# A normalisation split into two halves of four token tiles, six of eight tiles on ScalarE, in the last two steps of a convolution-attention-FFN kernel

## What was changed

It acts in the third and the fourth step only. The aggregation, the square root and the reciprocal are done for tiles 0 to 3 and for tiles 4 to 7 apart. The first half's aggregation stands behind the statistics of tile 3, inside VectorE's loop over the tiles, and its reciprocal behind those of tile 5. A new small operation makes `neg_mean`, minus the mean times the reciprocal, so that ScalarE can normalise with one activation (scale and bias per partition); ScalarE does so for tiles 0 to 5, VectorE with its former instruction for tiles 6 and 7. The destination is `val` in place of `xn2`, which lies in `q_t`, still read by the attention's output products. On ScalarE the first half's rounding stands before the second half's square root; on VectorE the first residue stands before the second half's reciprocal. The first two steps' code keeps its form.

```diff
@@ -96,6 +96,7 @@
         mean_var1 = sb("mean_var1", [P, TILES, 2])
         std1 = sb("std1", [P, TILES])
         rstd1 = sb("rstd1", [P, TILES])
+        neg_mean = sb("neg_mean", [P, TILES])
         stats = sb("stats", [P, TILES, 6])
         mean_var = sb("mean_var", [P, TILES, 2])
         std = sb("std", [P, TILES])
...
@@ -243,6 +244,10 @@
                 step(b - 1, 1)
                 step(b, 0)
             step(B - 1, 1, last=True)
+
+        def halves_done(b, half):
+
+            return B - 2 + 2 * (b - (B - 2)) + half + 1
 
         def run_batches(engine, step):
 
...
@@ -472,8 +477,8 @@
                 act.wait_ge(ready, value)
                 nc.scalar.activation(dst[:], src[:, :, 1], ACT.Sqrt, bias=eps_ln[:, 0:1]).then_inc(done, 1)
 
-            def round_transposed(dst, ready, done, first, b, free=None):
-                for n in range(4):
+            def round_transposed(dst, ready, done, first, b, free=None, pieces=range(4)):
+                for n in pieces:
                     half, c = n // 2, n % 2
                     if free is not None and c == 0:
                         act.wait_ge(free[half], b * 16 + 16)
...
@@ -584,10 +589,21 @@
                     nc.scalar.activation(kv_proj[:].rearrange("p c n -> p (c n)"), ps[:, 5, :], ACT.Copy).then_inc(kvp_done, 1)
                     if ahead:
                         next_transposed(f, 0, range(4))
-                    layer_std(std, mean_var, mv2_ready, std2_ready, b + 1)
-                    if ahead:
+                    if not ahead:
+                        for half in range(2):
+                            tiles = slice(half * HT, (half + 1) * HT)
+                            act.wait_ge(mv2_ready, halves_done(b, half))
+                            nc.scalar.activation(std[:, tiles], mean_var[:, tiles, 1], ACT.Sqrt,
+                                                 bias=eps_ln[:, 0:1]).then_inc(std2_ready, 1)
+                            act.wait_ge(neg_mean_ready, halves_done(b, half) - (B - 2))
+                            for t in range(half * HT, HT + 2 * half):
+                                nc.scalar.activation(val[:, t, :], t2[:, b, t, :], ACT.Identity, bias=neg_mean[:, t:t + 1],
+                                                     scale=rstd[:, t:t + 1]).then_inc(xn2_act, 1)
+                            round_transposed(xn_hi, xn2_t_ready, xn2_hi, 4, b, pieces=range(2 * half, 2 * half + 2))
+                    else:
+                        layer_std(std, mean_var, mv2_ready, std2_ready, b + 1)
                         projection(f, 0)
-                    round_transposed(xn_hi, xn2_t_ready, xn2_hi, 4, b)
+                        round_transposed(xn_hi, xn2_t_ready, xn2_hi, 4, b)
                     if ahead:
                         projection(f, 1)
 
...
@@ -658,6 +674,28 @@
             def step(count, ins):
                 taken[count] += 1
                 ins.then_inc(count, 1)
+
+            halves = [0]
+
+            def half_step(ins):
+                halves[0] += 1
+                ins.then_inc(dve_half, 1)
+
+            def half_mean_variance(half):
+                dve.wait_ge(dve_half, halves[0])
+                nc.vector.memset(idle[:, 0:1], 0.0)
+                for t in range(half * HT, (half + 1) * HT):
+                    last = nc.vector.bn_aggr(mean_var[:, t, :], stats[:, t, :])
+                last.then_inc(mv2_ready, 1)
+
+            def half_scale(b, half):
+                tiles = slice(half * HT, (half + 1) * HT)
+                dve.wait_ge(std2_ready, halves_done(b, half))
+                recip = nc.vector.reciprocal(rstd[:, tiles], std[:, tiles])
+                half_step(recip)
+                dve.wait_ge(dve_half, halves[0])
+                nc.vector.scalar_tensor_tensor(out=neg_mean[:, tiles], in0=mean_var[:, tiles, 0], scalar=-1.0,
+                                               in1=rstd[:, tiles], op0=ALU.mult, op1=ALU.mult).then_inc(neg_mean_ready, 1)
 
             def stepped(count, b):
                 dve.wait_ge(count, b * {dve_step1: STEPS1, dve_step2: STEPS2}[count] + taken[count])
...
@@ -909,16 +947,33 @@
                         dve.wait_ge(attn_ready, b * TILES + t + 1)
                         nc.vector.tensor_tensor(t2[:, b, t, :], ps[:, 4 + t % 4, 0:C], t2[:, b, t, :], ALU.add).then_inc(t2_done, 1)
                         if t >= 1:
-                            statistics(t2, stats, t2_done, [t - 1], b)
-                    step2(statistics(t2, stats, t2_done, [TILES - 1], b))
-                    mean_variance(stats, mean_var, dve_step2, mv2_ready, b)
-                    normalize(t2, xn2, mean_var, std, rstd, dve_step2, std2_ready, xn2_ready, b)
-
-                    nc.vector.tensor_copy(mean2[:, b, :], mean_var[:, :, 0])
-                    nc.vector.tensor_copy(rstd2[:, b, :], rstd[:])
+                            last = statistics(t2, stats, t2_done, [t - 1], b)
+                        if f is None and t == HT:
+                            half_step(last)
+                            half_mean_variance(0)
+                        if f is None and t == TILES - 2:
+                            half_scale(b, 0)
+                    if f is None:
+                        half_step(statistics(t2, stats, t2_done, [TILES - 1], b))
+                        half_mean_variance(1)
+                        residues(xn_hi, xn_lo, xn2_hi, xn2_lo, 4, b, range(1))
+                        half_scale(b, 1)
+                        for t in range(TILES - 2, TILES):
+                            nc.vector.tensor_scalar(val[:, t, :], t2[:, b, t, :], mean_var[:, t, 0:1], rstd[:, t:t + 1],
+                                                    ALU.subtract, ALU.mult).then_inc(xn2_ready, HT)
+                    else:
+                        step2(statistics(t2, stats, t2_done, [TILES - 1], b))
+                        mean_variance(stats, mean_var, dve_step2, mv2_ready, b)
+                        normalize(t2, xn2, mean_var, std, rstd, dve_step2, std2_ready, xn2_ready, b)
+
+                    kept = (nc.vector.tensor_copy(mean2[:, b, :], mean_var[:, :, 0]),
+                            nc.vector.tensor_copy(rstd2[:, b, :], rstd[:]))
+                    if f is None:
+                        step2(kept[0])
+                        step2(kept[1])
                     if one:
                         statistics(t2, stats1, x1_done, range(2, 4), n)
-                    residues(xn_hi, xn_lo, xn2_hi, xn2_lo, 4, b, range(2))
+                    residues(xn_hi, xn_lo, xn2_hi, xn2_lo, 4, b, range(1 if f is None else 0, 2))
                     if one:
                         step1(statistics(t2, stats1, x1_done, range(4, TILES), n))
                     residues(xn_hi, xn_lo, xn2_hi, xn2_lo, 4, b, range(2, 4))
...
@@ -1440,7 +1495,19 @@
                     if ahead:
                         for i in range(2):
                             projection(f, i)
-                    transposes(xn2, xn2_ready, TILES, xn2_t_ready, range(4, 8), b)
+                    if ahead:
+                        transposes(xn2, xn2_ready, TILES, xn2_t_ready, range(4, 8), b)
+                    else:
+                        for n2 in range(4):
+                            half, c = n2 // 2, n2 % 2
+                            pe.wait_ge(t2_done, b * TILES + HT + n2 + 1)
+                            if c == 0:
+                                pe.wait_ge(xn2_act, 6 * (b - (B - 2)) + HT + 2 * half)
+                            if n2 == 2:
+                                pe.wait_ge(xn2_ready, b * TILES + TILES)
+                            for i in range(HT):
+                                last = tr(ps[:, 4 + n2, i * P:(i + 1) * P], val[:, half * HT + i, c * P:(c + 1) * P], ident[:])
+                            last.then_inc(xn2_t_ready, 1)
                     for i in range(4):
                         half, hc = i // 2, i % 2
                         pe.wait_ge(xn2_lo, b * 4 + 2 * half + 2)
```

More of the change, by code:

```diff
@@ L220, in hybrid_kernel @@
             "kv_masked", "kvp_ready", "kvp_done", "qt_ready", "qt_done", "attn_ready", "t2_done"])
-        (mv2_ready, std2_ready, xn2_ready, xn2_t_ready, xn2_hi, xn2_lo, gh_ready, gh_done, dve_step1, dve_step2) = map(sem, [
-            "mv2_ready", "std2_ready", "xn2_ready", "xn2_t_ready", "xn2_hi", "xn2_lo", "gh_ready", "gh_done",
+        (dve_half, neg_mean_ready, xn2_act, mv2_ready, std2_ready, xn2_ready, xn2_t_ready, xn2_hi, xn2_lo, gh_ready, gh_done, dve_step1, dve_step2) = map(sem, [
+            "dve_half", "neg_mean_ready", "xn2_act", "mv2_ready", "std2_ready", "xn2_ready", "xn2_t_ready", "xn2_hi", "xn2_lo", "gh_ready", "gh_done",
             "dve_step1", "dve_step2"])
```

## What the kernel has to compute

```python
def _ln_t(v, eps=1e-05):
    m = jnp.mean(v, axis=-1, keepdims=True)
    s = jnp.var(v, axis=-1, keepdims=True)
    return (v - m) / jnp.sqrt(s + eps)

x = _L0_conv_ref(x, ...)
t = _to_tokens(x)
t = t + _L1_attn_ref(_ln_t(t), W_qkv, W_proj, b_proj)
t = t + _L1_ffn_ref(_ln_t(t), gfc1_w, gfc1_b, ...)     # the second norm
# the start of _L1_ffn_ref, with x = _ln_t(t):
gh = jax.nn.relu(jnp.einsum('bsd,hd->bsh', x, gfc1_w) + gfc1_b)
g = (jnp.einsum('bsh,eh->bse', gh, gfc2_w) + gfc2_b).mean(axis=1)
```

## The kernel as it stood

| what | value |
|---|---|
| time, median of 3 runs | 631.63 us (627.68 to 634.34) |
| the profiled execution's own time | 631.42 us |
| its span | 629.5 us |
| TensorE (PE) busy | 576.3 us, 92% |
| VectorE (DVE) busy | 434.2 us, 69% |
| ScalarE (ACT) busy | 264.9 us, 42% |
| chain that ended last | PE 76%, DVE 9%, ACT 4%, issue 2% |

### Profiler output for the unedited kernel

One profiled execution on the slowest core, in us unless ns is written; L12 is line 12 of the kernel. 1 busy time (PEld: TensorE's weight loads), 2 busy tenths in 40 slices (PEclk: granted clock), 3 DMA queues, 4 the chain that ended last, 5 costly groups with the idle time before them and its releaser, 6 DMA issues.

```text
span 629.5 us, 10158 instructions
## 1 busy us (share of the span) xinstructions
PE 576.3 (92%) x3644; PEld 471.4 (75%) x3644; DVE 434.2 (69%) x1073; ACT 264.9 (42%) x486; POOL 110.6 (18%) x108
## 2 busy tenths in 40 slices
PE   4787999989999899997988689999999999999994
PEld 2444874868748687486866579998899999999994
DVE  3777666887668885788225636784749779778747
ACT  4166465355653557523653320001444444444441
POOL 4201400006000060000300000001715513522500
PEclk9589899999999999998998979998999999999998
DMA  5603100150000300003700077990010231132001
GB/s 175 225 2 93 58 1 2 68 207 10 0 0 0 128 23 1 0 2 133 271 2 1 1 268 241 348 344 4 1 68 15 87 100 54 46 100 97 4 33 68
DMA packets 20391, 51.58 MB, mean 82 GB/s; under 512 B 2652, under 2 KB 5375, under 8 KB 19336
## 3 DMA queue, kind: packets, MB, share of 16 engines
q1 hardware_dynamic: 19256, 50.94, 22.8%
q10 hardware_dynamic: 1104, 0.23, 0.2%
HBM read 37.53 MB, written 12.58 MB: 80 GB/s over the span
## 4 chain that ended last, share of the span: by engine, by line
PE 76%; DVE 9%; ACT 4%; issue 2%; DVEq 0%; POOL 0%; ACTq 0%
PE ps L1193 29%; PE ps L1494 14%; PE ps L1477 10%; PE ps L1436 4%; PE ps L1300 2%; PE ps L1183 2%; PE ps L1234 2%; PE ps L1221 2%; PE ps L1243 2%; PE ps L1411 1%; DVE q_t L734 1%; PE ps L1291 1%; PE ps L1368 1%; PE ps L1309 1%; DVE xn L734 1%
## 5 line engine op out<-in xcount | busy, mean ns | idle before, releaser
L1105 DVE TENSOR_TENSOR h_lo<-h_f,h_hi 128x512 fp32r<-128x512 f32 x64 | 47.8, 747 | 46.3 <-ACT h_f L619 46.2
L616 ACT ACTIVATE h_hi<-ps,b_now 128x512 fp32r<-128x512 f32 x64 | 44.0, 688 | 81.9 <-PE ps L1193 81.9
L1494 PE MATMUL ps<-w_hi,h_lo 128*128 128x256 f32 x256 | 72.6, 284 | 0.0
L1494 PE MATMUL ps<-w_lo,h_hi 128*128 128x256 f32 x256 | 72.5, 283 | 0.0
L1494 PE MATMUL ps<-w_hi,h_hi 128*128 128x256 f32 x256 | 72.3, 283 | 0.0
L441 POOL TENSOR_TENSOR xb<-xc,b_now 128x256 f32<-128x256 f32 x32 | 35.9, 1150 | 157.6 <-DVE xc L962 89.1
L1477 PE MATMUL ps<-gate_pick,tv_ring 128*128 128x128 f32 x512 | 59.8, 282 | 0.9 <-DVE idle L949 0.9
L1477 PEld LDWEIGHTS ps<-gate_pick,tv_ring 128*128 128x128 f32 x512 | 59.6, 199 | 0.9 <-DVE idle L949 0.9
L752 DVE TENSOR_REDUCE neg_halves<-ps 128x1 f32<-128x512 f32 x64 | 40.0, 684 | 24.5 <-PE ps L1221 24.4
L1193 PE MATMUL ps<-xc_hi,w_hi 128*128 128x512 f32 x128 | 52.0, 406 | 0.0
L1193 PE MATMUL ps<-xc_lo,w_hi 128*128 128x512 f32 x128 | 51.7, 404 | 0.0
(11 more groups left out here) (215 smaller groups left out, 1220.6 us busy)
## 6 DMA issues: line engine op xcount, KB each, us to landing
tv_ring<-in_L_ffn_tv_W_dram SPq DMA_DIRECT2D x16, 1024.0 KB, 7.2
xin<-in_x_dram SPq DMA_DIRECT2D x4, 1024.0 KB, 4.8
t<-in_x_dram SPq DMA_DIRECT2D x4, 1024.0 KB, 5.9
normal_t<-xn_hi SPq DMA_DIRECT2D x8, 512.0 KB, 3.8
normal_t<-xn_lo SPq DMA_DIRECT2D x8, 512.0 KB, 3.8
xc_hi<-normal_t SPq DMA_DIRECT2D x8, 512.0 KB, 4.7
xc_lo<-normal_t SPq DMA_DIRECT2D x8, 512.0 KB, 5.5
out_dram<-res SPq DMA_DIRECT2D x7, 512.0 KB, 3.5
```

The source lines that it names most:

```text
L616: nc.scalar.activation(h_hi[:, j, :], ps[:, j % 2, :], ACT.Relu, bias=b1_now[:, half, j:j + 1])
L1105: nc.vector.tensor_tensor(h_lo[:, j, :], h_f32[:, j % 2, :], h_hi[:, j, :].bitcast(F32), ALU.subtract).then_inc(h_split, 1)
L1494: last = mm(ps[:, 4 + 2 * half + i // 2, (i % 2) * C:(i % 2 + 1) * C], hs[:, j, tok], ws[:, j, :], start=(j == 0 and k == 0 and i % 2 == 0 ...
```

## Forecast, written ahead of the run

The norm was taken to bound the 6.7 us between the attention's last product and the gate's first. Gains and losses summed to 0 to 1.4 us saved, likeliest 1 us of 631.6; forecast 630.5 us, range 627.0 to 634.0.

## Measured

Run time went up by 0.69%.

| | kernel before | with the change |
|---|---|---|
| median time of 20 runs each | 630.45 us (627.6 to 634.34) | 634.49 us (632.61 to 636.94) |
| ratio, 95% interval | | 1.0069 (1.0055 to 1.0084) |
| the profiled execution's own time, its span | 631.42 us, 629.5 us | 635.72 us, 634.0 us |
| mean granted TensorE clock of that execution | 0.958 | 0.948 |

The change makes the kernel 4.0 us slower. The forecast was 630.5 us, in a range of 627.0 to 634.0.

The account below looks back on a forecast made before the run.

Parts of the forecast that it names:

- the norm bounds the time between the last attention product and the gate: Fourth step, last attention product to gate's first product: the norm bounds these 6.7 us, all on the path once per step.
- VectorE's longer loop does not stall TensorE: Attention output loop: TensorE sets the pace, 7.19 us for eight tiles, and does not stall; VectorE's last add perhaps 0.5 us later.
- ScalarE's four activations for the first half take 0.27 us each: First half's normalising on ScalarE: four activations at about 0.27 us, half of a 512-wide rounding; transposes from about 1.7 us.
- the second square root waits behind the first half's roundings: On ScalarE: both roundings (1.08 us) precede the second square root (0.30 us), to about 3.7 us; tiles end at about 5.0 us.
- the gate starts 6.1 to 6.9 us after the last attention product: Gate's first product, behind second half's transposes of 1.1 or 1.9 us: at 6.1 to 6.9 us, where it was 6.7.
- the products cost what they cost before: Gate's products after the norm: the forecast's sum held no term for any change in their time.
- The way to the other side: Slower case, third and fourth step: ScalarE's square root/Identity changes or longer hand-overs cost some 1.5 us per step, ending at 634.7 us.

## Looking back

### Why the prediction was wrong

**The main cause of the measured outcome.** The change cuts TensorE's one wait of 3.9 us between the attention's output and the transposes of the normalised tiles into two of 2.5 us, in the third and in the fourth step, with 1.06 us of transposes between them. In the second wait the granted clock falls to 0.5, and the second half's transposes (1.94 us in place of 1.06) and the first products of the FFN's gate behind them run at that level: from the first of these products to the start of the last Relu that ScalarE applies to them it takes 7.24 and 7.33 us, before 5.92 and 6.83. Filled with sixteen transposes that nothing reads, in the second wait alone, the same kernel took 628.85 us in place of 634.49. With the waits filled in both kernels, the changed one took 628.69 and the one before 629.83 us. From the last attention product to that last Relu, both steps together, the filled kernels need 25.64 and 25.58 us, the unfilled ones 29.88 and 26.71. So the rearranged work by itself is neither slower nor faster there; it is TensorE's clock that makes the 3.2 us. The Trainium skill, page "TensorE: Matmul & The Clock Gate", Part 1, puts it as "the default state is throttled, and activity releases the throttle"; the traces agree, with 1.00 in the second half's transposes after a filled wait and 0.50 after an idle one.

**That the norm bounds the time between the last attention product and the gate: right.** TensorE waits there for ScalarE and VectorE in both kernels, and the chain runs through them.

**That VectorE's longer loop does not stall TensorE: right.** The 32 attention products took 7.17 us before and after. VectorE's last add starts 0.16 us after the last of them (359.79 against 359.63 us), where it started 0.05 us after it before: 0.1 us later, and not the 0.5 forecast.

**That ScalarE's four activations for the first half take 0.27 us each: wrong, by a factor of two.** They took 2.07 us, 0.52 each; the pair for the second half 1.09. The estimate halved the price of a rounding twice as wide (1.08 us for two), as if time went by width alone. The Trainium skill, page "ScalarE: Activation LUTs", section "What ACT_TABLE_LOAD costs", gives an activation 186 ns and 0.833 ns per element, 93 ns more for each per-partition scale or bias, less 93 ns where two overlap; an estimate from that page for 256 elements with both is 0.49 us, which the measured 0.52 bears out. VectorE needs 0.33 us for the same tile (2.67 us for eight). So the first half's transposes started 2.5 us after the last attention product, not 1.7, and the second half was normalised at 6.0 us, not 5.0.

**That the second square root waits behind the first half's roundings: right, and costlier than said.** Forecast was a result at about 3.7 us after the last attention product; it came at 4.4 us, 2.7 us after the second half was aggregated. With the second half's square root and reciprocal put ahead of the roundings and residue, the wait between the two halves shrank from 2.50 to 0.61 us and the kernel took 627.45 us, 7.0 below the change and 3.0 below the kernel before. That is not the price of the order alone, as the clock came back earlier too.

**That the gate starts 6.1 to 6.9 us after the last attention product: wrong.** It started at 7.65 and 7.66. With TensorE kept busy in both waits, in the same order, it started at 6.94 and 6.88, where the forecast for the higher clock was 6.1: these 0.8 us come of the two terms above. The other 0.7 to 0.8 us are the second half's transposes at the lower clock, which the forecast had as its upper end.

**That the products cost what they cost before: the step that failed most.** The prediction carried the clock only as a doubt on the transposes (1.1 or 1.9 us) and left the gate's products out of the sum, as if the change could not touch them. In the traces they are 1.82 of the 3.17 us by which the time from the last attention product to the last Relu grew in the two steps; with TensorE kept busy in the waits they took 5.9 us in each step of both kernels, and the 1.82 us were gone. The kernel before already showed what to look for: after its wait of 3.88 us the clock read 0.51 for the third step's transposes and 0.58 for the fourth step's first products.

**The way to the other side** was given as 1.5 us per step from changes between square root and Identity or from hand-overs, ending at 634.7 us. The time is close to 634.49, the mechanism is not, so the nearness is luck: the one table load ahead of the square roots in each step (1.28 us, at 281.00 and 352.43 us) runs under the attention products, and none stands between the square roots and the activations. Nor did the hand-overs cost 3 us: with the waits filled, the two kernels are equal there (25.64 and 25.58 us).

**ScalarE's share.** With the norm left undivided, six of eight tiles on ScalarE took 635.11 us, 4.6 above the kernel before: one wait of 4.77 us in place of 3.88, and the lower clock for sixteen transposes and the first products behind it.

**What stays open.** The time from the last attention product to the last Relu of the gate accounts for 3.2 of the 4.0 us; the rest is not located. The profiled pair is 4.5 us of span apart: 2.4 us arise ahead of the third step's attention output, 3.2 here, and elsewhere the changed kernel is 1.1 us quicker. Nor is it shown why the earlier second half, with TensorE kept busy, gained 1.9 us here and nothing in the whole (628.92 against 628.69 us); in its trace the granted clock was 0.71 in the value products of the fourth step's attention, which took 5.32 us there and 4.08 at 1.00 in the same order without filling.

### What to carry to other kernels

Before work on another engine is rearranged, list TensorE's waits that it makes or moves, read the granted clock behind the waits of the kernel as it is, and price what follows at both levels: here the whole difference in this part of the kernel, 3.2 us, was gone when TensorE was kept busy in the waits. When a chain is cut into halves, the second half's short link (a square root of 0.30 us) should not stand in an in-order queue behind the first half's long work: putting it ahead brought the kernel from 634.49 to 627.45 us, though with TensorE kept busy as well the order gained nothing in the whole. And an operation of half the width is not half the price: take the fixed part from rows of narrow operations.

### What the runs showed of the hardware

A burst of 1.06 us of transposes between two waits of 2.5 us did not keep the clock: it was at 1.00 through the burst and fell in the second wait. The second wait filled, or shortened to 0.61 us by the order, brought the time down by 5.6 and 7.0 us, more than the 4.0 us that the change had cost. The two differ in the clock: with the wait filled it stayed at 1.00, with the wait of 0.61 us it still fell, and the second half's transposes took 1.94 and 1.86 us. The granted clock also differs between executions of one kernel: over the whole execution it lay between 0.948 and 0.956 for the change (median 0.956), 0.950 and 0.965 for the kernel before (0.9615), 0.956 and 0.965 with both halves normalised first (0.965), and 0.964 and 0.973 with the change's two waits filled (0.972).
